# Query/key/value projection of a small transformer layer as ten fp32r products of high and low parts

**Trace summary.** The page is one execution under the profiler, slowest core; times in us unless marked ns, Lnnn a source line. Parts: engine busy times, 40 slices in busy tenths (PEclk is TensorE's granted clock), DMA queues, the critical chain, the costliest instruction groups (busy, mean ns, idle before and its releaser), DMA issues.

```text
span 208.2 us, 4009 instructions
## 1 busy us (share of the span) xinstructions
PE 188.5 (91%) x1301; PEld 135.3 (65%) x1301; DVE 142.2 (68%) x384; ACT 116.4 (56%) x366; POOL 104.4 (50%) x187
## 2 busy tenths in 40 slices
PE   7988967999899999999999898869889999999874
PEld 5745634566566656665666566548568998989774
DVE  3777061578877977797778676854488688587762
ACT  2556255368766966786687579875862322232100
POOL 7668162557777787768743947764232104003300
PEclk9999597699999999999999999999999999999999
DMA  5275101011011101110100000000000002020021
GB/s 159 77 205 134 15 2 19 0 20 24 1 21 19 19 6 19 19 20 2 19 3 0 5 3 0 0 0 3 0 0 3 2 2 76 0 79 0 0 94 57
DMA packets 6502, 5.86 MB, mean 28 GB/s; under 512 B 841, under 2 KB 6105, under 8 KB 6482
## 3 DMA queue, kind: packets, MB, share of 16 engines
q1 hardware_dynamic: 4194, 3.65, 5.9%
q0 software_dynamic: 1920, 1.57, 5.1%
q10 hardware_dynamic: 368, 0.39, 0.7%
HBM read 4.03 MB, written 1.57 MB: 27 GB/s over the span
## 4 chain that ended last, share of the span: by engine, by line
PE 44%; ACT 16%; POOL 15%; DVE 13%; issue 10%; POOLq 0%; DVEq 0%; ACTq 0%
POOL rstd L342 8%; PE ps_qkv L843 7%; PE ps_s L970 6%; PE ps_x L843 4%; PE ps_s L792 4%; ACT x L541 4%; PE ps_qkv L861 3%; POOL ve L340 3%; PE ps_s L972 3%; ACT p L468 3%; DVE oT L646 2%; ACT v_sb L487 2%; PE ps_pv L970 2%; POOL nbias L402 2%; ACT x2T L497 2%
## 5 line engine op out<-in xcount | busy, mean ns | idle before, releaser
L468 ACT ACTIVATE p<-ps_s,nmax 128x128 f32<-128x128 f32 x96 | 33.9, 380 | 0.0
L342 POOL TENSOR_TENSOR rstd<-ve,half_neg 128x1 f32<-128x1 f32 x48 | 28.4, 592 | 3.9 <-POOL ve L340 0.2
L610 DVE SCALAR_TENSOR_TENSOR cos_part<-ps_qkv,rstd,rope_sb 128x384 f32<-128x384 f32 x16 | 9.9, 617 | 25.9 <-PE ps_qkv L865 25.9
L417 POOL TENSOR_TENSOR H<-H,b 128x768 f32<-128x768 f32 x4 | 8.0, 2010 | 37.0 <-PE ps_pv L972 37.0
L329 POOL DMA_INDIRECT H<-in_tok_table,ids_seg_sb x16 | 24.2, 1512 | 4.4 <-issue 2.8
L367 POOL TENSOR_TENSOR qk<-cos_part,sin_part 128x384 f32<-128x384 f32 x16 | 16.0, 999 | 20.3 <-DVE sin_part L612 20.3
L970 PE MATMUL ps_s<-w_parts,hT_hi 128*128 128x384 f32 x72 | 21.9, 357 | 2.2 <-DVE hT_lo L741 1.3
L861 PE MATMUL ps_qkv<-wqkv,x1T 128*128 128x288 f32 x64 | 20.6, 448 | 2.2 <-ACT coef_b L463 1.4
L541 ACT ACTIVATE x<-H,nbias,rstd 128x192 f32<-128x192 f32 x16 | 8.8, 547 | 23.8 <-POOL nbias L402 23.8
L741 DVE TENSOR_TENSOR hT_lo<-h_act,hT_hi 128x512 fp32r<-128x512 f32 x24 | 21.2, 882 | 0.8
L468 ACT ACTIVATION_READ_ACCUMULATOR p<-ps_s,nmax 128x1 f32 x96 | 21.0, 219 | 0.0
(11 more groups left out here) (134 smaller groups left out, 446.4 us busy)
## 6 DMA issues: line engine op xcount, KB each, us to landing
out<-H SPq DMA_DIRECT2D x3, 384.0 KB, 2.6
w<-in_w_proj SPq DMA_DIRECT2D x1, 576.0 KB
rows_sb<-in_rows_in SPq DMA_DIRECT2D x2, 192.0 KB, 4.2
w<-in_w_fc SPq DMA_DIRECT2D x1, 384.0 KB
w<-in_w_fc SPq DMA_DIRECT2D x2, 192.0 KB
out<-H SPq DMA_DIRECT2D x4, 96.0 KB, 1.6
H<-in_tok_table,ids_seg_sb POOLq DMA_INDIRECT x16, 3.6
proj_sb<-in_qkv_low_rank ACTq DMA_DIRECT2D x2, 108.0 KB, 3.3
```

The costliest lines, as they stand in the source:

```text
L342: pool.tensor_tensor(rstd[k][b % 2][:, :], ve[k][:, :], half_neg[:, :], ALU.pow)\
L468: e = act.activation(p[:, h * T:(h + 1) * T], s_bank[h // 2][:, (h % 2) * T:(h % 2 + 1) * T], ACT.Exp, bias=nmax[:, h:h + 1], accum_out=rs ...
```

**Starting point.**

- time, median of 3: 210.48 us (210.35 to 213.78)
- profiled execution: own time / span: 210.03 / 208.2 us
- PE (TensorE) busy: 188.5 us, 91%
- DVE (VectorE) busy: 142.2 us, 68%
- ACT (ScalarE) busy: 116.4 us, 56%
- POOL (GpSimd) busy: 104.4 us, 50%
- granted TensorE clock, by fortieths of the span: 9 tenths or more, save slices 5, 7 and 8 (5, 7, 6 tenths)
- a middle step: first projection matmul starts / the rotary product that waits for the projection starts: 93.48 / 95.35 us
- the same instruction (ACT L541) in two successive middle steps: 89.01 / 96.11 us
- chain that ended last, by engine: PE 44%, ACT 16%, POOL 15%, DVE 13%, issue 10%

**Computes.**

```python
h = tok(x, segments)                          # embedding and layernorm with gamma, beta
def proj(A, W):  return x @ A @ W             # A: 192x48, W: 48x192; q, k, v each
q = q*cos + rot(q)*sin;  k = k*cos + rot(k)*sin
h = h + softmax(causal(q @ k.T / sqrt(32))) @ v @ o_w     # on layernorm(h)
h = h + ffn(layernorm(h))
```

**Modification.** The folded weight is kept as a high part (fp32r, written by ScalarE) and a low part (the remainder, four VectorE subtractions, `fold_low_parts`, placed behind step NORM0 = -2); TensorE waits for both before its pipeline begins. The tokens are transposed in two pieces instead of three. ScalarE copies 256 columns, rounding them to fp32r; VectorE then writes the low parts by two subtractions, placed between NORM0 and AGGR0 in its step, and only then is `x1_done` raised. The projection is five fp32r products for each half of 288 columns. One TensorE product ahead of the pipeline, which wrote a part of PSUM, is gone.

```diff
-                act.copy(wqkv[:, w], ps_w[n][:, 0:(2 - n % 2) * D]).then_inc(wqkv_done, 1)
+                act.copy(wqkv["hi"][:, w], ps_w[n][:, 0:(2 - n % 2) * D]).then_inc(wqkv_hi, 1)
...
-                    act.copy(x1T[:, :], ps_v[:, 0:XC * T]).then_inc(x1_done, 1)
+                    act.copy(x1T[:, 0:2 * T], ps_v[:, 0:2 * T]).then_inc(x1_hi, 1)
...
+                if is_row(t, TOKENS):
+
+                    b = t - TOKENS
+                    dve.wait_ge(x1_hi, b + 1)
+                    dve.tensor_tensor(x1T[:, 2 * T:3 * T], ps_v[:, 0:T], x1T[:, 0:T].bitcast(fp32), ALU.subtract)
+                    dve.tensor_tensor(x1T[0:64, T:2 * T], ps_v[64:128, T:2 * T], x1T[64:128, T:2 * T].bitcast(fp32),
+                                      ALU.subtract).then_inc(x1_done, 1)
                 if is_row(t, AGGR0):
...
+            def fold_low_parts():
+
+                for n in range(4):
+                    w = slice(n // 2 * 3 * D + n % 2 * 2 * D, n // 2 * 3 * D + (2 + n % 2) * D)
+                    dve.wait_ge(wqkv_hi, n + 1)
+                    dve.tensor_tensor(wqkv["lo"][:, w], ps_w[n][:, 0:(2 - n % 2) * D],
+                                      wqkv["hi"][:, w].bitcast(fp32), ALU.subtract).then_inc(wqkv_lo, 1)
...
+                if t == NORM0:
+                    fold_low_parts()
...
-            pe.wait_ge(wqkv_done, 4)
-
-            pe.matmul(ps_v[:, 2 * T:3 * T], ident_b[:, :], ident_b[:, :], start=True, stop=True)
+            pe.wait_ge(wqkv_hi, 4)
+            pe.wait_ge(wqkv_lo, 4)
...
                     pe.wait_ge(x1_done, b + 1)
+                    x1_chunk = lambda part, k, r: x1T[:, r * T:(r + 1) * T]
                     for i in range(2):
-                        pe.matmul(qkv[:, i * QKV:(i + 1) * QKV], x1T[:, 0:T], wqkv[:, i * QKV:(i + 1) * QKV],
-                                  start=True, stop=False, skip_group_check=True)
-                    for i in range(2):
-                        rows, k = slice(64 * i, 64 * (i + 1)), 2 - i
-                        mm = pe.matmul(qkv[:, i * QKV:(i + 1) * QKV], x1T[rows, k * T:(k + 1) * T],
-                                       wqkv[rows, 3 * D + i * QKV:3 * D + (i + 1) * QKV],
-                                       start=False, stop=True, skip_group_check=True)
-                    mm.then_inc(qkv_ps, 2)
+                        split_matmul(qkv[:, i * QKV:(i + 1) * QKV], x1_chunk, lambda part, k, r:
+                                     wqkv[part][:, 3 * k * D + i * QKV:3 * k * D + (i + 1) * QKV])\
+                            .then_inc(qkv_ps, 1)
...
                     for k in range(2):
-                        pe.transpose(ps_v[:, k * T:(k + 1) * T], H[:, b * D + k * 64:b * D + k * 64 + 128], ident[:, :])
-                    mm = pe.transpose(ps_v[0:64, 2 * T:3 * T], H[:, b * D + 128:(b + 1) * D], ident[:, :])
+                        mm = pe.transpose(ps_v[:, k * T:(k + 1) * T], H[:, b * D + k * 64:b * D + k * 64 + 128],
+                                          ident[:, :])
                     mm.then_inc(x1T_ps, 1)
```

More of the change, by code:

```diff
@@ L104, in lm_layer @@
         proj_mean = sb("proj_mean", [RANK, 3])
-        wqkv = sb("wqkv", [128, 2 * 3 * D])
+        wqkv = {"hi": sb("wqkv_hi", [128, 2 * 3 * D], f32r), "lo": sb("wqkv_lo", [128, 2 * 3 * D], f32r)}
         wo_sb = sb("wo_sb", [KH, 2 * D])
@@ L140, in lm_layer @@
         nbias = [sb(f"nbias{i}", [T, 1]) for i in range(2)]
-        x1T = sb("x1T", [128, XC * T])
+        x1T = sb("x1T", [128, XC * T], f32r)
         cos_part = sb("cos_part", [T, 2 * D])
@@ L199, in lm_layer @@
         wqkv_ps = sem("wqkv_ps")
-        wqkv_done = sem("wqkv_done")
+        wqkv_hi = sem("wqkv_hi")
+        wqkv_lo = sem("wqkv_lo")
         w_hi = sem("w_hi")
@@ L225, in lm_layer @@
         x1T_ps = sem("x1T_ps")
+        x1_hi = sem("x1_hi")
         x1_done = sem("x1_done")
```

**Forecast.** The prediction took a ring of in-order engines (VectorE, GpSimd, ScalarE), not TensorE, to pace the middle steps. It summed 210.5 + 6.3 (ring) + 1.6 (prologue) - 2 (rows 1 and 2) - 0.3 (last steps) = 216.1 us, range 212.3 to 219.3.

**Effect.** Run time went up by 6.1%.

The change made the kernel slower: 223.51 us (222.22 to 224.09) against 210.82 us in the runs made beside it, a ratio of 1.0613 with a 95% interval of 1.0555 to 1.0671. The profiled execution has a span of 221.6 us against 208.2 us, 13.4 us more. Busy PE rose only from 188.5 to 190.1 us, busy DVE from 142.2 to 152.3 us, and PE's share of the span fell from 91% to 86%.

The account below looks back on a forecast made before the run.

Parts of the forecast that it names:

- the last steps: Steps at the end, taken as paced by ScalarE: forecast to gain about 0.3 us.
- the prologue and the first rows: Before the middle steps: +1.6 us for added subtractions in the prologue, -2 us for shorter projections of rows 1 and 2.
- what paces the middle steps: Middle steps of 7.10 us: in-order waits among VectorE, GpSimd and ScalarE set the pace; nothing there waits for the projection.
- The shorter projection: Middle steps: ten fp32r products cost about 1.3 us against 1.87, saving some 0.5 us beside the ring.
- The rival it named: Middle steps: TensorE's waits for ScalarE's exponentials set the pace; 0.45 us saved in some 13 steps, 205 us; chance of faster 0.05.
- the growth of the loop: Middle steps: two subtractions ahead of the aggregates add about 0.6 us, to 7.7 us, in some 10 steps: +6.3 us.
- The delay itself: Prologue: four weight subtractions, about 1.8 us, and the token split, 0.5, cost about +2, less 0.5 saved: +1.6 us.
- The 2 us given back: Rows 1 and 2, taken as TensorE-bound at the lower clock: the shorter projection saves about 1 us each, -2 us.

**Why the prediction was wrong.**

The measured cause. The change lost 13.4 us of span: 6.75 in nine middle steps, 4.48 up to the first row's second normalization, and 2.19 in the last steps. The first and largest part comes from the two VectorE subtractions that make the tokens' low parts, since with them moved behind the aggregates of the statistics, and all else kept, the kernel took 216.57 us instead of 223.51 and its middle steps 7.27 us instead of 7.96; and with the old fp32 projection and those two subtractions alone the steps were 7.96 us as well. The second part comes from TensorE's clock, since with idle TensorE given useless products in the prologue the kernel took 219.07 us. With both edits it took 211.93 us, 0.6% above the kernel before. Of the last 2.19 us, 0.86 are the loop again, and 1.55 a dip of the clock whose cause stays open.

The forecast was 5.6 us more, and measured are 12.7 us in the times and 13.4 in the span. Of the 7.8 us between forecast and span, 4.9 lie in the prologue and the first rows, 2.5 in the last steps and 0.4 in the middle steps.

Right: the direction, and what paces the middle steps. The prediction said that the steps of 7.10 us are paced not by the 91% busy TensorE but by a loop: VectorE's aggregates, GpSimd's work on them, ScalarE's second normalization, the transpose, and VectorE again. The chain that ended last bears it out: from one second normalization to the next (89.01 to 96.11 us) it runs through ScalarE, VectorE and GpSimd and holds no TensorE product. Only the way back differs: it is not the transpose but ScalarE's own row of four operations from 89.01 to 90.46 us that VectorE waits for. The shorter projection, 1.41 instead of 1.75 us (the 1.87 us of the prediction ran on to VectorE's start behind it), brought nothing to the middle steps. The rival it named, that TensorE and the exponentials set the pace and the time falls to 205 us, did not come about.

Mis-sized: the growth of the loop. It was put at 0.6 us a step, from the two subtractions alone, and measured 0.86 us (7.96 against 7.10) in most steps. The 0.62 us were right. The rest is a collision: with the loop's new timing VectorE's embedding sum starts 0.01 to 0.02 us ahead of GpSimd's power and not 0.02 to 0.03 us behind it, and the power takes 0.80 instead of 0.57 us. With that sum moved elsewhere in the step the power took 0.57 us and the step 7.74 us. That the total of this term came near, 6.75 us against the 6.3 forecast, is in part luck: nine steps and not ten follow it, the first of them was already long in the kernel before (7.60 us), and in three, at 7.72 to 7.86 us, the clock dipped, and the sum started behind the power, which took 0.55 to 0.57 us.

The failed step: the prologue and the first rows. The prediction took 1.6 us for the weight's and the first tokens' subtractions, and gave back 2 us through shorter projections of rows 1 and 2 at the low clock, -0.4 us in all; measured is +4.48. It counted the delay and left out what the idle time does to TensorE's clock. The delay itself was right: row 0's projection started 2.08 us later (15.40 against 13.32), with about 2 forecast, though by a sum that does not come out, since the 1152 columns of the weight's four subtractions would take 2.6 us at the rate that it names (0.29 us for 128 columns) and not 1.8; they took 1.53. But TensorE waited 1.78 us for the weight's low parts and 1.09 us for the tokens', and the granted clock was at half from 13 to 33 us, where before it was whole until about 20 and at half from there to 26. Row 0's projection therefore took 2.70 us (15.40 to 18.10) instead of 1.65 with TensorE kept busy, each of the four coefficient pairs with its warm-up product 1.26 instead of 0.76 us, and row 1's projection started 5.32 us late (28.34 against 23.02). With TensorE kept busy through both waits, row 0's projection started at 15.11 us, still late, but row 1's only 1.20 us late, and row 0's second normalization came at 46.34 us instead of 50.37. And with the old projection and the tokens' two subtractions alone, row 0's projection started as before (13.33 us) behind a wait of 1.88 us, and row 1's, the same products, 3.48 us late at the fallen clock. The Trainium skill, "TensorE: Matmul & The Clock Gate", section "What's actually happening", says that activity is what lifts the array's clock from a throttled default; this case agrees, with 0.50 after the waits and 1.00 when they were filled.

The 2 us given back were mis-sized too. At the low clock the projections of rows 1 and 2 became 0.8 us shorter each (2.70 against 3.51 us, and 2.77 against 3.55), but from row 1's projection to row 0's second normalization only 0.84 us were gained. Row 2 was not bound by TensorE alone: in the kernel before its projection waited 1.45 us for a copy on ScalarE.

Also missed: the last steps, forecast 0.3 us shorter and measured 2.19 us longer. Of that, 8.46 - 6.91 = 1.55 us are one step in which a hidden chunk of the MLP ran at half clock (2.43 against 1.36 us for the five products); the two steps from row 9 to row 11 add 0.86 us through the loop (7.93 and 7.42 against 7.41 and 7.08, and much the same, 7.93 and 7.43, with the old projection and the two subtractions alone), and another is 0.21 us shorter. Where this dip falls is not fixed: with the subtractions behind the aggregates it was not in this step, but from about 204 to 210 us in the drain, where the last stretch was 58.4 instead of 55.4 us. Behind 44 us the profiled executions of the two kernels with the fp32 projection show no dip, and those of all five with the ten products show one or more. That speaks for the shorter projection, which leaves TensorE less to do, as their cause, but with one profiled execution of each kernel this is not shown.

**What to carry to other kernels.**

Ask of each new instruction in which engine's order it stands and which other engine waits for what comes right behind it: two subtractions of 0.29 us, with their side effects, cost 0.86 us a step ahead of the aggregates and 0.17 us behind them. Shortening an engine that is 91% busy gains nothing where a loop of waits through other engines sets the step. And a new wait on TensorE can cost more than the delay that it brings, where the clock falls in it or behind it: here 3.48 us were lost where row 0's projection started no later than before, and useless products in the changed kernel's two waits gave back 4.03 us.

**What the runs showed of the hardware.**

A VectorE operation with two operands in SBUF and a GpSimd operation that reads SBUF held each other up here, and which started first decided who waited. With VectorE's embedding sum of 0.38 us ahead by 0.01, 0.06 or 0.15 us, GpSimd's power took 0.80, 0.75 or 0.66 us instead of 0.57 (the first and the last in the changed kernel, the middle one in the kernel before), so it ended 0.81 us behind the start of the sum each time; with the sum 0.02 us behind, the power took 0.57 us and the sum its 0.38. The other way round, the sum took 1.05 us where it started 0.15 us behind a GpSimd addition of 0.99 us. The Trainium skill, "SBUF — State Buffer", section "Who interferes with whom", states that a VectorE instruction with two inputs in SBUF contends with a GpSimd instruction that reads SBUF, that the order of issue decides who blocks, and that a VectorE instruction with at most one input in SBUF, outside its two-port modes, is free of it. The trace agrees: in the kernel with the subtractions behind the aggregates, VectorE's residual addition, of one operand in PSUM and one in SBUF, ran from 104.77 to 105.12 us beside a power that took 0.57 us.

TensorE's granted clock fell from 1.00 to 0.57 and then 0.50 in the stretches from 13 to 16 us after a single wait of 1.88 us (the old projection with the two subtractions), with the projection already running, and in the kernel before it fell between 19 and 20 us, behind a wait of 0.77 us ahead of row 1's transposes. Falls come also in three middle steps of the changed kernel (60 to 64, 90 to 96 and 114 to 120 us), where no loss shows: those steps took 7.73, 7.86 and 7.72 us, against 7.96 us in most others. The chain that ended last does run through TensorE's slowed products in each of them (61.30 to 65.43 us in the first), but the embedding sum then starts behind GpSimd's power, and the collision drops out. The step behind the first took 8.04 us; the two together are still 0.15 us shorter than twice 7.96.
